# Fused transformer block: q projected as first and second halves of all heads, in pairs of tiles

### What is the reference?

```python
def _neg_half(x):
    x1, x2 = jnp.split(x, 2, axis=-1)
    return jnp.concatenate([-x2, x1], axis=-1)

q = (x @ wq).reshape(b, t, HQ, K)          # HQ = 16, K = 64
k = (x @ wk).reshape(b, t, HKV, K)         # HKV = 4
v = (x @ wv).reshape(b, t, HKV, V)
q = q * cos + _neg_half(q) * sin
k = k * cos + _neg_half(k) * sin
qg = q.reshape(b, t, G, HKV, K)
scores = jnp.einsum('btghk,bThk->bghtT', qg, k)
mask = jnp.tril(jnp.ones((t, t), bool))
scores = jnp.where(mask, scores, -jnp.inf) / np.float32(np.sqrt(K))
p = jax.nn.softmax(scores, axis=-1)
out = jnp.einsum('bghtT,bThv->btghv', p, v).reshape(b, t, HQ * V)
return out @ wo
```

### What was edited?

The weights of q are loaded as two sets of 128 columns for a key head: the first halves (32 columns) of its four query heads, and the second halves. An entry "a" projects the first halves for 512 tokens, "b" the second halves; a and b stand together in one step. VectorE multiplies a with cosine into SBUF and with sine in place in PSUM, does the same with b, adds b's cosine-side product to a's bank and subtracts b's bank from a's cosine product. The exchanged tiles of q are left out. k is projected as before. The round's table of projections, the tables HIGH_AT and LOW_AT and the count of small DMAs follow.

```diff
 HKV, G, HD = 4, 4, 64
+HH = HD // 2
 E, HID = 8, 256
...
 NTT = NTOK // P
-WQK = 2 * 2 * P + 2 * HD + HD
-W_K = 4 * P
+WQK = 2 * P + 2 * HD + HD
+W_K = 2 * P
+WIN = 2 * 2 * P + 2 * HD + HD
 W_V = W_K + 2 * HD
...
 ROW_AT = 5
-READER = {"max": "V", "row": "A", "k": "V", "v": "V", "q": "V", "r": "V", "turn": "V", "out": "V", "in2": "V", "gap": "-"}
+READER = {"max": "V", "row": "A", "k": "V", "v": "V", "a": "V", "b": "V", "turn": "V", "out": "V", "in2": "V", "gap": "-"}
...
-PROJ = {0: ("k", 0), 2: ("k", 1), 4: ("q", 0, 0), 6: ("r", 0, 0), 8: ("q", 0, 1), 9: ("r", 0, 1), 11: ("v",),
-        13: ("q", 1, 0), 15: ("r", 1, 0), 17: ("q", 1, 1), 19: ("r", 1, 1)}
+PROJ = {0: [("k", 0)], 2: [("k", 1)], 5: [("a", 0), ("b", 0)], 9: [("a", 1), ("b", 1)], 13: [("v",)]}
 OUTP = {21: ("turn", 0), 23: ("turn", 1), 25: ("turn", 2), 27: ("turn", 3), 30: ("out", 0), 33: ("out", 1)}
...
-HIGH_AT = {5: 0, 12: 1, 22: 2}
-LOW_AT = {6: 0, 15: 1, 25: 2}
+HIGH_AT = {4: 0, 12: 1, 13: 2}
+LOW_AT = {4: 0, 13: 1, 15: 2}
...
         if not last and s in PROJ:
-            now.append(PROJ[s])
+            now += PROJ[s]
         if not first and s in OUTP:
...
             load_nat(1)
-            sp.dma_start(wraw, w_kv.rearrange("h p n -> p h n")).then_inc(wraw_in, 16)
+            for pair in range(2):
+                for half in range(2):
+                    src = w_kv[:, :, 2 * P * pair:2 * P * pair + P].rearrange("h p (g a f) -> p h g a f", g=2, a=2)
+                    dst = wraw[:, :, half * P + HD * pair:half * P + HD * pair + HD].rearrange("p h (g f) -> p h g f", g=2)
+                    for g in range(2):
+                        sp.dma_start(dst[:, :, g, :], src[:, :, g, half, :]).then_inc(wraw_in, 16)
+            sp.dma_start(wraw[:, :, W_K:], w_kv[:, :, 4 * P:WIN].rearrange("h p n -> p h n")).then_inc(wraw_in, 16)
             sp.dma_start(woraw, w_o.rearrange("h p n -> p h n")).then_inc(wo_in, 16)
...
                              (rbb[:, :], router_b.partition_broadcast(P)), (rw[:, :], router_w),
-                             (cosb[:, :, :], cos_t), (sinb[:, :, :], sin_t)):
+                             (cosb[:, :, :], cos_t), (sinb[:, 1, :], sin_t[:, 1, :]),
+                             *[(sinb[HH * g:HH * g + HH, 0, :], sin_t[HH:HD, 0, :]) for g in range(G)]):
                 sp.dma_start(dst, src).then_inc(late_in, 16)
...
-            def spread_q(n, p, c):
-
-                landed = (qk_in, q1_in)[c]
+            def spread_q_high(n, p, pair, c):
+
+                landed = (qk_in, q1_in)[pair]
                 sp.wait_ge(r_hi, 3 * n + 2 + c)
-                for h in range(2):
-                    src = qhi[HD * h:HD * h + HD, c, :]
-                    sp.dma_start(qB[0:HD, p, 2 * c + h, :], src).then_inc(landed, 16)
-                    sp.dma_start(qA[HD:P, p, 2 * c + h, :], src).then_inc(landed, 16)
+                for g in (2 * pair, 2 * pair + 1):
+                    src = qhi[HH * g:HH * g + HH, c, :]
+                    sp.dma_start(qA[HD + HH * c:HD + HH * c + HH, p, g, :], src).then_inc(landed, 16)
+                    sp.dma_start(qB[HH * c:HH * c + HH, p, g, :], src).then_inc(landed, 16)
+
+            def spread_q_low(n, p, pair, c):
+
+                landed = (qk_in, q1_in)[pair]
                 sp.wait_ge(r_lo, 3 * n + 2 + c)
-                for h in range(2):
-                    sp.dma_start(qA[0:HD, p, 2 * c + h, :], qlo[HD * h:HD * h + HD, c, :]).then_inc(landed, 16)
+                for g in (2 * pair, 2 * pair + 1):
+                    sp.dma_start(qA[HH * c:HH * c + HH, p, g, :], qlo[HH * g:HH * g + HH, c, :]).then_inc(landed, 16)
+
+            def spread_q(n, p, pair):
+
+                spread_q_high(n, p, pair, 0)
+                spread_q_high(n, p, pair, 1)
+                spread_q_low(n, p, pair, 0)
+                spread_q_low(n, p, pair, 1)
...
                 if t == 2:
-                    act.wait_ge(wraw_in, 16)
+                    act.wait_ge(wraw_in, 16 * NWRAW)
                     act.activation(wsplit[:, :, 0, :], wraw, ACT.Copy).then_inc(w_hi, 1)
...
                 kind = e[0]
-                if kind in "kqrv":
+                if kind in "kabv":
                     if e == ("k", 0):
...
                     h = e[-1]
-                    w0 = W_K if kind == "k" else (2 * e[1] + (kind == "r")) * P
+                    w0 = {"a": 0, "b": P, "k": W_K}[kind]
                     for k, (c, a) in enumerate(halves):
...
                     if g == 0 and e[2] == 0:
-                        pe.wait_ge(qk_in, 144 * n + 144)
+                        pe.wait_ge(qk_in, 240 * n + 240)
                     if g == 2 and e[2] == 0:
-                        pe.wait_ge(q1_in, 96 * n + 96)
+                        pe.wait_ge(q1_in, 192 * n + 192)
                     w = min(4, PIECES[e[2]][0][0] + 1 - 4 * PIECES[e[2]][0][1]) * P
...
                 bank = i % SB
-                nxt = e[0] in ("k", "q", "r", "v") or (e[0] in ("max", "row") and e[1] >= G)
+                nxt = e[0] in ("k", "a", "b", "v") or (e[0] in ("max", "row") and e[1] >= G)
                 prev = e[0] in ("turn", "out")
...
                     v.tensor_tensor(rp1[0:HD, 0, h], src[0:HD, :], cosb[0:HD, 1, h], ALU.mult).then_inc(r_mul, 1)
-                    v.wait_ge(r_mul, 8 * it + 2 * e[1] + 1)
+                    v.wait_ge(r_mul, 10 * it + 2 * e[1] + 1)
                     v.tensor_tensor(src[0:HD, :], src[HD:P, :], sinb[HD:P, 1, h], ALU.mult).then_inc(r_mul, 1)
-                    v.wait_ge(r_mul, 8 * it + 2 * e[1] + 2)
+                    v.wait_ge(r_mul, 10 * it + 2 * e[1] + 2)
                     ins = v.tensor_tensor(rp1[0:HD, 0, h], src[0:HD, :], rp1[0:HD, 0, h], ALU.add)
...
                     ins = v.tensor_tensor(vb[:, p, :, HD + 2:VW], both, vb[:, p, :, 0:HD], ALU.subtract)
-                elif kind == "q":
-                    h = slice(e[2] * 512, (e[2] + 1) * 512)
-                    if e == ("q", 1, 0):
+                elif kind == "a":
+                    h = slice(e[1] * 512, (e[1] + 1) * 512)
+                    v.tensor_tensor(rp1[:, 1, h], src, cosb[:, 0, h], ALU.mult)
+                    v.tensor_tensor(src, src, sinb[:, 0, h], ALU.mult).then_inc(r_mul, 1)
+                    return
+                elif kind == "b":
+                    h = slice(e[1] * 512, (e[1] + 1) * 512)
+                    firsts = side_banks[(bank - 1) % SB]
+                    if e[1] == 0:
                         v.wait_ge(r_lo, 3 * it + 1)
-                    ins = v.tensor_tensor(rp1[:, 1 - e[1], h], src, cosb[:, 0, h], ALU.mult)
-                elif kind == "r":
-                    h = slice(e[2] * 512, (e[2] + 1) * 512)
+                    v.tensor_tensor(rp1[:, 0, h], src, cosb[:, 0, h], ALU.mult).then_inc(r_mul, 1)
                     v.tensor_tensor(src, src, sinb[:, 0, h], ALU.mult).then_inc(r_mul, 1)
-                    v.wait_ge(r_mul, 8 * it + 5 + 2 * e[1] + e[2])
-                    ins = v.tensor_tensor(rp1[:, 1 - e[1], h], src, rp1[:, 1 - e[1], h], ALU.add)
+                    v.wait_ge(r_mul, 10 * it + 6 + 3 * e[1])
+                    v.tensor_tensor(rp1[:, 0, h], firsts, rp1[:, 0, h], ALU.add).then_inc(side_V, 1)
+                    v.wait_ge(r_mul, 10 * it + 7 + 3 * e[1])
+                    ins = v.tensor_tensor(rp1[:, 1, h], rp1[:, 1, h], src, ALU.subtract)
                 elif kind == "max":
...
```

More of the change, by code:

```diff
@@ L121, in side_work @@
     return steps
-PROLOGUE = ([PROJ[s] for s in sorted(PROJ)] + [("max", G, n) for n in range(len(PIECES))] + [("row", G)]
+PROLOGUE = ([e for s in sorted(PROJ) for e in PROJ[s]] + [("max", G, n) for n in range(len(PIECES))] + [("row", G)]
             + [("max", G + 1, n) for c in sorted(EARLY) for n in EARLY[c]])
@@ L131, in count @@
     return sum(1 for e in entries if (e[0] != "gap" if eng is None else reader(e) == eng))
-ROTATED = [("k", 1), ("r", 0, 1), ("r", 1, 1)]
+ROTATED = [("k", 1), ("b", 1), ("b", 1)]
 def flat(steps):
@@ L407, in build @@
         eps_in, eps_set = sem("eps_added"), sem("eps_set")
-        NCONST, NLATE = 2, 7
+        NCONST, NLATE, NWRAW = 2, 11, 9
         block = ctx.enter_context(nc.Block())
@@ L1193, in side @@
                 mm.then_inc(side_full, 1)
-                if e == ("r", 1, 1):
+                if e == ("v",):
                     pe.wait_ge(side_full, base["n"] + count(entries[:i + 1]))
```

### Where does the old version spend its time?

The page is one execution under the profiler, slowest core; times in us unless marked ns, Lnnn a source line. Parts: engine busy times, 40 slices in busy tenths (PEclk is TensorE's granted clock), DMA queues, the critical chain, the costliest instruction groups (busy, mean ns, idle before and its releaser), DMA issues.

```text
span 1291.0 us, 35821 instructions
## 1 busy us (share of the span) xinstructions
PE 1102.7 (85%) x14728; PEld 824.7 (64%) x14728; DVE 1047.2 (81%) x2425; ACT 871.3 (67%) x1508; POOL 999.5 (77%) x795
## 2 busy tenths in 40 slices
PE   4879886799999999999999999999999995600991
PEld 2777774466776767767677676776776774600881
DVE  5677765889998899999989989899898875591675
ACT  3746572598888898888889888888888892100330
POOL 2655875599899988989999888898898994236454
PEclk8989997899999999999999999999999998555995
DMA  6250002331221211222122221222120200032793
GB/s 224 48 147 2 2 18 76 81 78 39 71 59 47 77 38 54 64 65 72 38 56 61 58 79 46 54 64 56 56 55 23 51 2 1 0 118 59 225 301 146
DMA packets 49247, 90.83 MB, mean 70 GB/s; under 512 B 8897, under 2 KB 19137, under 8 KB 48833
## 3 DMA queue, kind: packets, MB, share of 16 engines
q1 hardware_dynamic: 46128, 81.21, 22.1%
q0 software_dynamic: 2960, 7.38, 2.2%
HBM read 43.96 MB, written 13.01 MB: 44 GB/s over the span
## 4 chain that ended last, share of the span: by engine, by line
PE 55%; DVE 19%; POOL 13%; issue 4%; ACT 3%; SPq 3%; DMA 2%; POOLq 0%; DVEq 0%; ACTq 0%
PE psS L1207 7%; PE psS L1206 7%; POOL probs L714 5%; PE psS L1228 4%; PE psS L1229 4%; PE psS L1230 4%; PE psO L1132 4%; PE psO L1120 4%; PE psT L1132 3%; PE psT L1155 3%; POOL rows_in L742 2%; PE psT L1149 2%; PE psS L1210 2%; POOL probs L654 2%; PE psT L1120 2%
## 5 line engine op out<-in xcount | busy, mean ns | idle before, releaser
L714 POOL TENSOR_TENSOR probs<-arena,probs 128x512 f16<-128x512 f32 x576 | 655.2, 1161 | 76.1 <-ACT probs L912 73.7
L924 ACT ACTIVATE arena<-psS 128x512 f32<-128x512 f32 x576 | 338.1, 587 | 98.1 <-PE psS L1207 57.4
L912 ACT ACTIVATE probs<-arena 128x512 f16<-128x512 f32 x576 | 361.2, 627 | 15.0
L1228 PE MATMUL psS<-vb,probs 128*128 128x65 f16 x2304 | 302.4, 193 | 8.1 <-DVE arena L1653 3.8
L1229 PE MATMUL psS<-vb,probs 128*128 128x64 f16 x2304 | 303.7, 194 | 0.0
L1230 PE MATMUL psS<-vb,probs 128*128 128x65 f16 x2304 | 301.8, 192 | 0.0
L1228 PEld LDWEIGHTS psS<-vb,probs 128*128 128x128 f16 x2304 | 220.2, 97 | 72.3 <-issue 18.9
L1229 PEld LDWEIGHTS psS<-vb,probs 128*128 128x128 f16 x2304 | 215.3, 97 | 59.3
L1206 PE MATMUL psS<-arena 128*128 128x512 f16 (+3 forms) x768 | 250.0, 326 | 0.2
L1207 PE MATMUL psS<-arena 65*128 65x512 f16 (+3 forms) x768 | 245.8, 328 | 0.0
L1230 PEld LDWEIGHTS psS<-vb,probs 128*128 128x128 f16 x2304 | 216.7, 98 | 0.0
(11 more groups left out here) (271 smaller groups left out, 2735.2 us busy)
## 6 DMA issues: line engine op xcount, KB each, us to landing
arena<-arena SPq DMA_DIRECT2D x240, 128.0 KB, 2.4
arena<-w_exp_dram SPq DMA_DIRECT2D x40, 384.0 KB, 4.2
arena<-xnT_d SPq DMA_DIRECT2D x16, 512.0 KB, 3.4
wkv<-w_d SPq DMA_DIRECT2D x16, 352.0 KB, 4.2
rows_in<-arena POOLq DMA_DIRECT2D x1, 2580.0 KB, 20.5
arena<-rows_in SPq DMA_DIRECT2D x40, 64.5 KB, 3.3
arena<-x_dram SPq DMA_DIRECT2D x4, 512.0 KB, 5.2
hres<-x_dram SPq DMA_DIRECT2D x4, 512.0 KB, 4.8
```

Source lines behind the costliest of these rows:

```text
L714: pool.tensor_tensor(pl[:, r, :], pf[:, r, :], ph[:, r, :], ALU.subtract).then_inc(lo_P, 1)
L912: act.activation(ph[:, s % RING, :], pf[:, s % RING, :], ACT.Copy).then_inc(b_hi, 1)
L924: act.activation(pf[:, s % RING, :], score_banks[s % SCORES], ACT.Exp).then_inc(b_exp, 1)
L1228: pe.matmul(dst, high, vb[:, p, j, 0:OW], start=first, stop=False, skip_group_check=True)
```

### What were the times without the change?

| | us |
|---|---|
| median of three runs | 1293.07 |
| lowest and highest | 1291.06, 1294.33 |
| the profiled execution, its own time | 1292.88 |
| span of its profile | 1291.0 |

### What was expected?

TensorE was taken as busy nearly all of a round, VectorE and GpSimd close behind. About 0.6 us saved over fifteen rounds gives 9 us, prologue costs 2: 1293 - 9 + 2 gives 1286 us, range 1271 to 1302.

### Did it help?

The edit cost 4.3% of the run time.

The changed kernel took 1348.01 us (median of four runs, 1347.78 to 1353.35) against 1293.68 us for the kernel before: the ratio is 1.043, with a 95% interval of 1.040 to 1.046. It is slower by 54 us.

The account below looks back on a forecast made before the run.

Parts of the forecast that it names:

- TensorE is bound nearly everywhere, and 2.6 us of its work a round go.: Whole round: TensorE busy nearly throughout, VectorE and GpSimd close behind; four of eleven projections removed, 2.6 us of TensorE.
- Steps 0 to 13 get 0.5 to 2 us longer, by VectorE's 3.4 us brought forward, with four banks to trail.: Steps 0 to 13: five VectorE operations come forward, VectorE 22.7 us against 20.3; four banks trail about 2 us; 0.5-2 us longer.
- the held bank: Projection pairs at steps 5 and 9: the first bank is held until its third reader, delaying fills; no separate size.
- Steps 14 to 35 return 1.95 us, less what GpSimd keeps.: Steps 14 to 35: three projections go, 1.95 us; VectorE is freed; GpSimd, full in rounds with normalisation work, keeps part.
- The prologue keeps its length; more DMA issues may cost 1 to 2 us.: Prologue: a chain of VectorE readers that keeps its length; smaller first loads and more DMA issues may cost 1-2 us.
- The strongest way to the other side: Bursts at steps 5 and 9 stall TensorE, stretch 2.6 us a round, ending near 1301 us; slower by over 0.3%: 0.30.

### Why was the prediction wrong?

The forecast was 1286 us, a gain of 8 us, with a range up to 1302; the change cost 54 us. From the first exponential of the rounds to the last, the trace of the kernel before has 834.9 us and that of the changed kernel 881.3 us; the prologue gave another 8.7 us, counted from the end of the small attention layer.

The main cause of the measured outcome: q's second halves tie together what had been two independent chains, and the new chain (both roundings on ScalarE, both low halves on GpSimd, twelve copies) no longer fits between the projections and the first use of q at step 22. With k's rotated sum in a buffer of its own, making the second rounding and low half for 8 of 1,024 columns and leaving out half of the copies took the time from 1331.7 to 1295.1 us, and the rounds from 867.4 to 830.9 us. The second cause is a reuse of a buffer: b's first product waited for GpSimd's low half of k, and with a buffer of its own for k the kernel took 1331.7 and not 1348.0 us.

With both gone the rounds are 4 us shorter than in the kernel before, and of the longer prologue 6.7 us stay. But that last kernel also leaves out about 3.2 us of ScalarE and GpSimd work a round that the kernel before does, so it shows where the waits are, not that the change would come out even. The kernel before has the same number of roundings and low halves and places the second of them at steps 22 and 25; that their place costs, and not their number, is argued from this, and no run moved them alone.

Step by step:

- "TensorE is bound nearly everywhere, and 2.6 us of its work a round go." True, and worth something by itself: with two of three matmuls left out for each exchanged tile the kernel before fell to 1272.9 us, 21.7 us for 26 us of matmuls. In the changed kernel steps 14 to 20 did get 1.7 us shorter (9.87 to 8.13 us). They stopped at 1.15 us a step, the length of ScalarE's two operations on a step's 512 columns (0.58 and 0.63 us, with a slight overlap) and of GpSimd's one (1.16 us).
- "Steps 0 to 13 get 0.5 to 2 us longer, by VectorE's 3.4 us brought forward, with four banks to trail." They got 3.0 us longer, so this term was too small. Three things were missed. VectorE waits for GpSimd's low half of k, 0.95 us idle in the middle of the pair, with TensorE 1.62 us idle behind it; step 7 grew by 1.6 us, of which a buffer of its own for k takes 0.7 back; what the held bank costs stays open. ScalarE's second rounding stands next to the first, 0.8 us at step 13. And q's first projection moved from step 4 to 5, which leaves TensorE waiting 0.91 us at step 4 for VectorE; steps 4 to 6 grew by 0.8 us, and no run took this away. With k's own buffer, the second rounding small and half the copies steps 4 to 13 stand 1.4 us above before, inside what was forecast, with VectorE busy 21.7 of 22.2 us. That VectorE's load is this remainder is read from the busy time and the waits; no run took it away alone.
- "Steps 14 to 35 return 1.95 us, less what GpSimd keeps." This is the step that failed in its mechanism. They returned nothing on average (31.65 us before, 31.64 after): 1.7 us won in steps 14 to 20 was lost again in steps 21 to 23. GpSimd was seen as full only in rounds with normalisation work. But the tables move its low half of the second halves from step 25 to 15, next to the other at 13, and a busy share over 33 us does not show that 4.3 us of low halves within three steps, where it had been 2.1, must be paid by step 21, when TensorE needs the low parts. The twelve copies behind them were put at nothing: with the second rounding small step 22 grew from 1.84 to 3.22 us, waiting for them. The sum also gave these steps too much: 1.95 us returned against 0.5 to 2 us lost is a net of -0.05 to 1.45 us before GpSimd keeps anything, and the forecast wrote 0.2 to 1.5.
- "The prologue keeps its length; more DMA issues may cost 1 to 2 us." The first exponential came at 247.8 and not 239.4 us, the first row maximum at 237.5 and not 229.1. From the end of the small attention layer ScalarE's first rounding of q starts after 16.5 and not 10.8 us, since the first pair of heads is complete only when VectorE has done all four tiles of q, and VectorE idles 2.25 us for k's low half on the way; with k's own buffer it is 14.1 us, and the first exponential comes 2.0 us sooner. The other 3.1 us lie between that rounding and the first row maximum, where twelve copies of one pair start in series where it had been six; no run took copies out there. The copies were counted as cheap there and in the rounds, and it is their number, not their bytes, that is paid: they are of 64 KB and start 0.63 us apart, and those of the kernel before were of 128 KB and started 0.5 to 0.64 us apart.
- "The strongest way to the other side is that the bursts stall TensorE, 1301 us." The direction was right and the stretch grew by 3.0 us where this had 2.6, but 8 us is a seventh of the loss, since it still let the later steps return 1.95 us and left out the chain behind the bursts. (2.6 less 1.95 us over fifteen rounds is 10 us and gives 1303 us.)
- Not foreseen either: after some of the idle stretches of 1.75 to 2.09 us TensorE's clock was at its lower level, 20.5 us in rounds 1 to 14, worth at most some 10 us. With k's own buffer, the second rounding small and half the copies it fell once in these rounds.

### What carries over to other kernels?

When a change removes work from the engine that binds, list every dependency that it joins (a buffer used twice, two halves that must both be ready) and lay each chain from its first producer to its first consumer against the time between them, on all engines and on the issue queue; the busy shares of a stretch will not show it. Two waits that end at nearly the same place hide each other: in the three steps that held them, taking away one gave 0.1 us a round or lost 0.3, and taking away both gave 1.9. Look also at what a moved piece of work had been filling: the projection that left step 4 left a wait of 0.9 us there. Copies inside SBUF that start one by one from a queue are paid by their number, so a layout that doubles their count needs its time counted.

### What did the runs show of the hardware?

A VectorE addition of 128x512 with both operands in SBUF took 4.74 us in a stretch where GpSimd ran four operations, 4.48 us together, without a gap, and over the 32 additions of that run between 0.67 and 7.0 us (median 1.1 us); with one operand in PSUM, in the changed kernel, the same addition took 0.67 to 0.68 us in all 32 cases, 30 of them with a GpSimd operation running beside it. The Trainium skill, page "SBUF — State Buffer", section "Who interferes with whom", says that a VectorE instruction with two SBUF inputs contends with a GpSimd instruction that reads SBUF, and that the order of issue decides which of the two is blocked. The trace agrees: the addition started 0.3 us after GpSimd's first operation and ended 0.56 us after its last, and in the second pair of a round, where no GpSimd operation was running when it started, it took 0.68 us in 15 of 15 rounds. It adds that VectorE was not let in between GpSimd's four operations. The kernel took 88 us more than with k's own buffer alone; TensorE's clock was at its lower level for 133 us of rounds 1 to 14 there and for 10 us without this edit, so part of it can be the clock. Moving one operand out of PSUM to free its bank was the costliest edit of this study.
